# One-hot blocks of the routing stage: three engines share the work anew, and the gather list gets its own signal

## Chip, cores and metric

The kernel runs on one core of a Trainium2 chip. The metric is device microseconds of one execution; the median of three runs stands for the kernel.

## What is computed

A graph layer followed by a mixture of experts over 3125 tokens of 256 features. The change lies in the second part, between the choice of two experts for each token and the experts' matrix products:

```python
logits = xt @ Wr + br                                # 8 experts
probs = jax.nn.softmax(logits, axis=-1)
top_p, top_idx = jax.lax.top_k(probs, 2)
weights = top_p / top_p.sum(axis=-1, keepdims=True)
h = gelu(einsum('end,edh->enh', xe, W1) + b1)        # xe: normalised tokens
y = einsum('enh,ehd->end', h, W2) + b2
out = sum over the two chosen experts of weight * y
```

The reference computes every expert for every token; the kernel computes the two that are chosen, so it must first make a list that says which token lies in which slot.

## The kernel before, in words

The tokens lie in NT = 25 tiles of 128 (a token is a partition of a tile). Each token has two choices, so there are 2 * NT = 50 entries per partition. SC = 56 slot tiles of 128 slots take them, grouped by expert. In lines 1664 to 1752 VectorE works out the softmax, the two choices and, for each of the 50 entries, a slot position; it splits the position into `lane` (position modulo 128) and `tile_of` (position over 128), in `lt16` as 16-bit floats.

Then the list is turned round, from "entry to slot" to "slot to entry", by matrix products with one-hot blocks. For entry n:

- `LO[:, n, :]` (128 wide) is 1 where the slot's lane is this entry's lane, else 0: the lane block.
- `V2[:, 1, n, :]` (56 wide) first is 1 where the slot tile is this entry's tile (the tile block), and is then multiplied by `iota_p`, the partition's number, which is the token's place in its tile.
- `V2[:, 0, n, :]` (56 wide) is the tile block times n + 1, the entry's number.
- TensorE adds `LO[:, n, :]` (transposed) times `V2[:, :, n, :]` over the 50 entries into `Q[2]` (line 1120). Each slot then holds the number of its entry and the place of its token.

The work goes in five parts of PART = 10 entries. VectorE makes the lane blocks of the first three parts (LO_DVE = 3, line 1761, 1280 elements per partition in one instruction), all tile blocks (line 1763, 560 elements), and both products (lines 1766 and 1768). GpSimd makes the lane blocks of the last two parts, one instruction for each of 20 entries (line 605). TensorE waits for `s_onehots` (VectorE's part is done) and, in the last two parts, for `s_lanes` (GpSimd's).

After its five parts VectorE makes the records (lines 1770 to 1783: which expert each slot tile belongs to), then waits for `s_perm`, the end of TensorE's 50 products, and turns `Q[2]` into two lists: `gidx`, the rows to gather (line 1794), and `sidx`, the rows to scatter to (line 1801). Only then does it signal `s_routed`, for which GpSimd, ScalarE, TensorE and VectorE itself wait. GpSimd copies two indices (line 616) and issues two indirect DMAs (line 621) for each pair of slot tiles; TensorE transposes what lands (line 1134), ScalarE copies the transposes (line 840), and the loop over the experts' products begins (lines 1149 and 1166).

Everything is written out by hand: each engine runs its own program in order, and semaphores order them. `link` makes VectorE wait for its own last instruction. `A`, `R` and `small` are large buffers that hold many things: `V2`, `lt16`, `lane` and the lists' working values lie in `A`, `LO` in `R`, `iota_p` in `small`, the lists and records in `route`, `Q[2]` in `ph`.

Of the kernel before, what the change touches and what calls it, by code (L numbers as in the profile page):

```python
# [5 lines left out]
P = 128  # L6
F32, F16, I32 = mybir.dt.float32, mybir.dt.float16, mybir.dt.int32
# [13 lines left out]
PART = 10  # L21
LO_DVE = 3
SLOT_ROWS = 256
# [6 lines left out]
def build_gnn_moe(nc, x, src, dst, gcn_W, gcn_b, lin_W, lin_b, gate_W, gate_b, bn_gamma, bn_beta,  # L30
# [60 lines left out]
    with ExitStack() as ctx:  # L91
# [3 lines left out]
        def sem(name):  # L95
            return ctx.enter_context(nc.semaphore(name))
# [136 lines left out]
        LO = R[:, 0:NT * P].bitcast(F16).rearrange("p (t n) -> p t n", n=P)  # L233
        V2 = A[:, 0:2 * NT * SC].bitcast(F16).rearrange("p (v t n) -> p v t n", v=2, n=SC)
        lt16 = A[:, 22 * 256 + 64:22 * 256 + 64 + 2 * NT].bitcast(F16).rearrange("p (v t) -> p v t", v=2)
        wts = route[:, 0:2 * NT].rearrange("p (k t) -> p k t", k=2)
# [39 lines left out]

        s_const0, s_const, s_pads, s_ident = sem("const0"), sem("const"), sem("pads"), sem("ident16")
        s_edges, s_xlast, s_par, s_gcnw, s_linw = (sem(n) for n in ("edges", "xlast", "par", "gcnw", "linw"))
# [36 lines left out]
        s_b2 = sem("b2")  # L315
        s_lanes = sem("lanes")
        s_xg = [sem(f"xg{i}") for i in range(4)]
# [67 lines left out]
        def ring_full(engine, sems):  # L385

            for i in range(4):
                engine.wait_ge(sems[i], 16 * ((NT - i + 3) // 4))
# [135 lines left out]
        def _(pool):  # L524
# [75 lines left out]
            pool.wait_ge(s_tri, 4)  # L600
            pool.wait_ge(s_lanes, 1)
            ring_full(pool, s_xh_st)
            for c in range(LO_DVE, 2 * NT // PART):
                for n in range(c * PART, (c + 1) * PART):
                    last = pool.tensor_scalar(LO[:, n, :], iota16, lane[:, n:n + 1], None, ALU.is_equal)  # L605
                last.then_inc(s_lanes, 1)


            pool.wait_ge(s_routed, 1)
            ring_full(pool, s_xh_st)  # L610

            def gather_x(n, i, count, first):

                if not first:
                    pool.wait_ge(s_xgT, n - 1)
                pool.tensor_copy(gi[:, 2 * i:2 * i + 2], gidx[:, ds(n * 2, 2)]).then_inc(s_gcopy, 1)  # L616
                pool.wait_ge(s_gcopy, count)
                pool.sem_inc(s_hold, 1)
                for h in range(2):
                    j = 2 * i + h  # L620
                    pool.indirect_dma_start(out=XGr[j], out_offset=None, in_=xn_dram[:, :],  # L621
                                            in_offset=bass.IndirectOffsetOnAxis(ap=gi[:, j:j + 1], axis=0)
                                            ).then_inc(s_xg[j], 16)
# [24 lines left out]
            for n in range(3):  # L648
                gather_x(n, n % 2, n + 1, n < 2)
            turn(0, True, U)  # L650
            with pool.Fori(1, NB - 2) as b:
# [6 lines left out]
        def _(act):  # L658
# [174 lines left out]


            act.activation(halfb, halfb, ACT.Gelu)
            act.wait_ge(s_routed, 1)

# [26 lines left out]
        def _(pe):  # L864
# [41 lines left out]
            pe.wait_ge(s_gcnw, 16)  # L906
            pe.wait_ge(s_ident, 1)

# [206 lines left out]
            for n in range(2 * NT):  # L1115
                if n % PART == 0:
                    pe.wait_ge(s_onehots, n // PART + 1)
                    if n // PART >= LO_DVE:
                        pe.wait_ge(s_lanes, 2 + n // PART - LO_DVE)
                mm = pe.matmul(Q[2][:, 0:2 * SC].rearrange("p (v t) -> p v t", v=2), LO[:, n, :], V2[:, :, n, :],  # L1120
                               start=(n == 0), stop=(n == 2 * NT - 1))
            mm.then_inc(s_perm, 1)


            pe.wait_ge(s_routed, 1)

# [64 lines left out]
        def _(dve):  # L1191
# [16 lines left out]
            dve.wait_ge(s_const, 8)  # L1208
            dve.tensor_copy(ident16[:], ident[:]).then_inc(s_ident, 1)
            dve.wait_ge(s_edges, 48)  # L1210
# [545 lines left out]

            dve.sem_inc(s_lanes, 1)  # L1757
            for c in range(2 * NT // PART):
                r = slice(c * PART, (c + 1) * PART)
                if c < LO_DVE:  # L1760
                    dve.tensor_tensor(LO[:, r, :], spread_to(lt16[:, 0, r], P),
                                      iota16.rearrange("p (a n) -> p a n", a=1).to_broadcast([P, PART, P]), ALU.is_equal)
                link(dve.tensor_tensor(V2[:, 1, r, :], spread_to(lt16[:, 1, r], SC),
                                       iota16[:, 0:SC].rearrange("p (a n) -> p a n", a=1).to_broadcast([P, PART, SC]),
                                       ALU.is_equal))
                link(dve.tensor_tensor(V2[:, 0, r, :], V2[:, 1, r, :], spread_to(iota16[:, c * PART + 1:(c + 1) * PART + 1], SC),
                                       ALU.mult))
                dve.tensor_scalar(V2[:, 1, r, :], V2[:, 1, r, :], iota_p, None, ALU.mult).then_inc(s_onehots, 1)

            ids = rt(18).rearrange("p t e -> p (t e)")[:, 0:SC]  # L1770
            spare_ids = rt(19).rearrange("p t e -> p (t e)")[:, 0:SC]
# [10 lines left out]
                              float(E - 1), None, ALU.min)  # L1782
            dve.tensor_scalar(records[:, 0, 0:2], ids[:, 0:2], float(E - 1), None, ALU.min)
            dve.wait_ge(s_perm, 1)
            v1, lane_s = Q[2][:, 0:SC], Q[2][:, SC:2 * SC]
            sf = [rt(16 + a).rearrange("p t e -> p (t e)")[:, 0:SC] for a in range(4)]
            slot_id = A[:, 21 * 256 + 64:21 * 256 + 64 + SC]
            filled, vi, vh, tok = sf
            link(dve.tensor_scalar(filled, v1, 0.0, None, ALU.is_gt))
            link(dve.tensor_scalar(vi.bitcast(I32), v1, -1.0, 0.0, ALU.add, ALU.max))  # L1790
            link(dve.tensor_scalar(vh.bitcast(I32), vi.bitcast(I32), 1, None, ALU.arith_shift_right))
            link(dve.tensor_copy(tok, vh.bitcast(I32)))
            link(dve.scalar_tensor_tensor(out=tok, in0=tok, scalar=float(P), in1=lane_s, op0=ALU.mult, op1=ALU.add))
            dve.tensor_copy(gidx, tok)
            link(dve.tensor_scalar(vh.bitcast(I32), vi.bitcast(I32), 1, None, ALU.bitwise_and))
            link(dve.tensor_copy(vi, vh.bitcast(I32)))
            link(dve.scalar_tensor_tensor(out=vi, in0=tok, scalar=2.0, in1=vi, op0=ALU.mult, op1=ALU.add))
            link(dve.tensor_tensor(vi, vi, slot_id, ALU.subtract))
            link(dve.tensor_tensor(vi, vi, filled, ALU.mult))
            link(dve.tensor_tensor(vi, vi, slot_id, ALU.add))  # L1800
            dve.tensor_copy(sidx, vi).then_inc(s_routed, 1)


            dve.wait_ge(s_b2, 16)
            dve.wait_ge(s_routed, 1)

# [80 lines left out]
```

## Time and profile before

| | us |
|---|---|
| median of 3 runs (851.26 to 851.93) | 851.7 |
| the profiled execution's own time | 852.5 |
| its span in the trace | 850.7 |

Busy time in the span: TensorE 691.0 us (81%), VectorE 530.0 (62%), ScalarE 388.4 (46%), GpSimd 333.8 (39%). The chain that ended last is 67% TensorE, 14% VectorE, 4% GpSimd and 4% ScalarE. An instruction's duration in the trace runs from its start to its end; the next one on the same engine may start a little before that.

### The profile page before, as it was taken

Reading aid. Unit: us, or ns where it says so; the run is one execution under the profiler, and the core shown is the slowest. Engines: PE = TensorE matmul, PEld = TensorE weight load, DVE = VectorE, ACT = ScalarE, POOL = GpSimd, SP = SyncE. Lnnn points to the kernel's source line nnn. Section 1 sums busy time; section 2 is a strip of 40 time slices with the busy share of each in tenths; the row PEclk is TensorE's granted clock in tenths of the full one; section 3 lists DMA queues with packets and bytes.
Section 4 is the critical chain, followed back from the end, with each engine's and each line's share of the span. In section 5 each row is a group of like instructions: output and inputs, shape, how many; then the busy total and the mean of one; then the engine's idle time right before and its main releaser. Section 6 shows DMA issues by size and latency. Waiting matters only on the chain.

```text
span 850.7 us, 19729 instructions
## 1 busy us (share of the span) xinstructions
PE 691.0 (81%) x6508; PEld 557.5 (66%) x6509; DVE 530.0 (62%) x1494; ACT 388.4 (46%) x746; POOL 333.8 (39%) x382
## 2 busy tenths in 40 slices
PE   4588999999999994936761189999999999999900
PEld 4365566666888884513761169999999999998800
DVE  6888877777888773789468524444444444444446
ACT  0685555554555552767450044444444444455400
POOL 1000776666777772420003733334343344443110
PEclk9999999999999997875555589999999999999965
DMA  8978544544677685912520011111111111111066
GB/s 279 362 250 268 168 147 156 159 150 141 217 230 247 214 259 184 344 50 74 205 74 0 6 45 39 52 48 45 49 44 49 49 49 49 49 51 39 15 234 243
DMA packets 60829, 113.41 MB, mean 133 GB/s; under 512 B 6835, under 2 KB 39895, under 8 KB 60378
## 3 DMA queue, kind: packets, MB, share of 16 engines
q1 hardware_dynamic: 47542, 76.82, 26.9%
q0 software_dynamic: 13056, 35.67, 13.1%
q8 instruction: 39, 0.64, 0.3%
q14 instruction: 28, 0.23, 0.1%
q10 hardware_dynamic: 164, 0.05, 0.0%
HBM read 87.02 MB, written 25.50 MB: 132 GB/s over the span
## 4 chain that ended last, share of the span: by engine, by line
PE 67%; DVE 14%; DMA 5%; POOL 4%; ACT 4%; issue 3%; SPq 1%; POOLq 0%; DVEq 0%; ACTq 0%
PE ph L1149 18%; PE ph L985 12%; PE pa L1166 9%; PE ph L1166 8%; PE pa L957 6%; PE pb L1015 3%; POOL R L605 2%; PE px L1025 2%; PE pb L1102 2%; DMA A<-expert_rows 2%; PE px L1134 2%; PE pa L924 1%; PE ph L969 1%; PE pa L1096 1%; DVE B L1624 1%
## 5 line engine op out<-in xcount | busy, mean ns | idle before, releaser
L552 POOL DMA_INDIRECT WALL<-message_table,route x160 | 170.5, 1066 | 121.4 <-DMA message_table<-WALL 51.8
L853 ACT ACTIVATE A<-ph,params,small 128x256 f32<-128x256 f32 (+1 forms) x256 | 121.8, 534 | 164.9 <-PE ph L1149 164.9
L1149 PE MATMUL ph<-A,WALL 128*128 128x256 f16 (+1 forms) x1536 | 188.6, 261 | 2.4 <-ACT A L840 1.3
L1829 DVE TENSOR_SCALAR A<-A,small 128x1024 f16<-128x1024 f32 (+1 forms) x64 | 43.3, 687 | 182.5 <-ACT A L853 182.5
L985 PE MATMUL ph<-WALL 128*128 128x160 f16 x1600 | 151.4, 232 | 4.0 <-ACT WALL L714 4.0
L1149 PEld LDWEIGHTS ph<-A,WALL 128*128 x1536 | 139.3, 98 | 20.4 <-issue 3.6
L985 PEld LDWEIGHTS ph<-WALL 128*128 128x128 f16 x1600 | 115.8, 97 | 48.7 <-issue 15.5
L714 ACT ACTIVATE WALL<-pa 128x500 f16<-128x500 f32 x128 | 74.8, 585 | 111.4 <-PE pa L957 111.1
L635 POOL DMA_INDIRECT expert_rows<-R,route x56 | 55.3, 987 | 171.3 <-DVE R L1815 162.2
L1166 PE MATMUL pa<-WALL,A 128*128 x672 | 91.8, 273 | 0.0
L1416 DVE TENSOR_SCALAR R<-WALL 128x500 f16<-128x500 f16 x256 | 91.4, 357 | 0.0
L1166 PE MATMUL ph<-WALL,A 128*128 x672 | 90.7, 273 | 0.8 <-DVE A L1833 0.8
L957 PE MATMUL pa<-R 128*128 128x500 f16 x256 | 76.3, 382 | 2.1 <-DVE R L1416 1.7
L1833 DVE SCALAR_TENSOR_TENSOR A<-A,small 128x1024 f16<-128x1024 f32 (+1 forms) x64 | 72.9, 1150 | 2.0
L1415 DVE TENSOR_SCALAR R<-WALL,src_lo 128x128 f16<-128x128 f16 x256 | 68.8, 269 | 8.1 <-PE pa L957 6.6
L1166 PEld LDWEIGHTS ph<-WALL,A 128*128 128x128 f16 x672 | 64.1, 98 | 8.6 <-issue 1.1
L1166 PEld LDWEIGHTS pa<-WALL,A 128*128 128x128 f16 x672 | 63.9, 98 | 7.6
L621 POOL DMA_INDIRECT R<-token_table,route x56 | 55.9, 998 | 32.3 <-POOL route L616 23.7
L1435 DVE TENSOR_TENSOR A<-A,ph 128x40 f32 x208 | 39.6, 190 | 30.0 <-PE ph L985 9.2
L840 ACT ACTIVATE A<-px 128x1024 f16<-128x1024 f16 x28 | 28.6, 1021 | 49.1 <-PE px L1134 49.1
L605 POOL TENSOR_SCALAR R<-A 128x128 f16<-128x128 f16 x20 | 20.1, 1024 | 62.4 <-DVEq L1757 62.4
L675 ACT ACTIVATE WALL<-WALL 128x1024 f32<-128x1024 f32 x32 | 33.6, 1049 | 18.6 <-DMA WALL<-in_L_ffn_W 18.6
(320 smaller groups left out, 921.5 us busy)
## 6 DMA issues: line engine op xcount, KB each, us to landing
WALL<-in_L_ffn_W SPq DMA_DIRECT2D x16, 1024.0 KB, 10.9
S<-in_L_ffn_W SPq DMA_DIRECT2D x32, 512.0 KB, 4.0
w_parts<-WALL SPq DMA_DIRECT2D x16, 512.0 KB
WALL<-w_parts SPq DMA_DIRECT2D x2, 4096.0 KB, 15.4
WALL<-in_x SPq DMA_DIRECT2D x8, 768.0 KB, 8.4
A<-expert_rows SPq DMA_DIRECT2D x6, 1024.0 KB, 8.1
message_table<-WALL SPq DMA_DIRECT2D x5, 640.0 KB, 8.7
token_table<-R SPq DMA_DIRECT2D x25, 128.0 KB, 1.7
```

The source lines that it names most:

```text
L552: pool.indirect_dma_start(out=GS[:, r, :], out_offset=None, in_=t_dram[:, :], in_offset=bass.IndirectOffsetOnAxis(ap=src_g[:, u * ROWS_G + ...
L621: pool.indirect_dma_start(out=XGr[j], out_offset=None, in_=xn_dram[:, :], in_offset=bass.IndirectOffsetOnAxis(ap=gi[:, j:j + 1], axis=0)). ...
L635: pool.indirect_dma_start(out=y_dram[:, :], out_offset=bass.IndirectOffsetOnAxis(ap=si[:, j:j + 1], axis=0), in_=Y[j], in_offset=None).the ...
L714: act.activation(ACH[i][:, :, j * WINDOW:(j + 1) * WINDOW], PA[j % 2][:, 0:CELLS].rearrange("p (h w) -> p h w", h=NT), ACT.Copy).then_inc( ...
L853: last = act.activation(HF[:, c * SLOT_ROWS + h * w:c * SLOT_ROWS + (h + 1) * w], UP[:, c % 4, h * w:(h + 1) * w], ACT.Gelu, bias=params[: ...
L957: last = pe.matmul(PA[j % 2][:, 0:CELLS], OHL[j % RING][b], OHC[j % RING][b], start=(b == 0), stop=(b == PAIR - 1))
L985: mm = pe.matmul(Z[i][:, m, 0:COLS], TT[:, t, v * D + m * P:v * D + (m + 1) * P], ACH[i][:, t, :], start=(t == 0 and v == 0), stop=(t == N ...
L1149: last = pe.matmul(UP[:, c % 4, h * rows:(h + 1) * rows], w[:, ds(e, 1), k, c * P:(c + 1) * P].rearrange("p a h -> p (a h)"), XT16[i][:, v ...
L1166: last = pe.matmul(DOWN[i][h][:, 0:D], hv[:, c * SLOT_ROWS + h * P:c * SLOT_ROWS + (h + 1) * P], w[:, ds(es[h % len(es)], 1), c, :].rearra ...
L1415: dve.tensor_scalar(OHL[j % RING][b], iota_l, src_lo[:, t:t + 1] if isinstance(t, int) else src_lo[:, ds(t, 1)], None, ALU.is_equal)
L1416: last = dve.tensor_scalar(OHC[j % RING][b], iota_c, cidx[:, t:t + 1] if isinstance(t, int) else cidx[:, ds(t, 1)], None, ALU.is_equal)
L1833: last = dve.scalar_tensor_tensor(out=lo, in0=f, scalar=shs[:, ds(e, 1)], in1=hi, op0=ALU.mult, op1=ALU.subtract)
```

## The change

- VectorE makes all tile blocks, now into a buffer of their own (`TILES`), and all lane blocks; GpSimd makes none.
- ScalarE, idle there before, makes the products. In the first three parts (NUM_ACT = 3) it multiplies each of the ten tile blocks by its entry's number, one instruction for each; in all five parts it multiplies the ten tile blocks by `iota_p` in one instruction. The product with the number in the last two parts stays on VectorE.
- `s_lanes` counts tile blocks and VectorE's two products: ScalarE waits for it. `s_products` counts ScalarE's parts: TensorE waits for it beside `s_onehots`, which now counts the lane blocks.
- VectorE signals `s_routed` a first time when `gidx` is written, then writes `sidx`, and makes the records after it; the second signal comes behind the records. GpSimd gathers three pairs of slot tiles after the first signal; its first scatter and the three other engines wait for the second.
- ScalarE's one Gelu of two columns, which loads the table for the loop, comes behind its products.
- One semaphore (`s_ident`) is given up; TensorE waits for `s_const` at 9 in its place.

```diff
-LO_DVE = 3
+NUM_ACT = 3
...
+        TILES = A[:, 11 * 256:11 * 256 + NT * SC].bitcast(F16).rearrange("p (t n) -> p t n", n=SC)
...
             pool.wait_ge(s_tri, 4)
-            pool.wait_ge(s_lanes, 1)
-            ring_full(pool, s_xh_st)
-            for c in range(LO_DVE, 2 * NT // PART):
-                for n in range(c * PART, (c + 1) * PART):
-                    last = pool.tensor_scalar(LO[:, n, :], iota16, lane[:, n:n + 1], None, ALU.is_equal)
-                last.then_inc(s_lanes, 1)
             pool.wait_ge(s_routed, 1)
             ring_full(pool, s_xh_st)
...
             for n in range(3):
                 gather_x(n, n % 2, n + 1, n < 2)
+            pool.wait_ge(s_routed, 2)
             turn(0, True, U)
...
+            for c in range(2 * NT // PART):
+                act.wait_ge(s_lanes, c + 1 if c < NUM_ACT else c + 1 + (c - NUM_ACT + 1))
+                if c < NUM_ACT:
+                    for n in range(c * PART, (c + 1) * PART):
+                        act.activation(V2[:, 0, n, :], TILES[:, n, :], ACT.Copy, scale=float(n + 1))
+                r = slice(c * PART, (c + 1) * PART)
+                act.activation(V2[:, 1, r, :], TILES[:, r, :], ACT.Copy, scale=iota_p).then_inc(s_products, 1)
             act.activation(halfb, halfb, ACT.Gelu)
-            act.wait_ge(s_routed, 1)
+            act.wait_ge(s_routed, 2)
...
                 if n % PART == 0:
                     pe.wait_ge(s_onehots, n // PART + 1)
-                    if n // PART >= LO_DVE:
-                        pe.wait_ge(s_lanes, 2 + n // PART - LO_DVE)
+                    pe.wait_ge(s_products, n // PART + 1)
...
-            pe.wait_ge(s_routed, 1)
+            pe.wait_ge(s_routed, 2)
...
-            dve.sem_inc(s_lanes, 1)
             for c in range(2 * NT // PART):
                 r = slice(c * PART, (c + 1) * PART)
-                if c < LO_DVE:
-                    dve.tensor_tensor(LO[:, r, :], spread_to(lt16[:, 0, r], P),
-                                      iota16.rearrange("p (a n) -> p a n", a=1).to_broadcast([P, PART, P]), ALU.is_equal)
-                link(dve.tensor_tensor(V2[:, 1, r, :], spread_to(lt16[:, 1, r], SC),
-                                       iota16[:, 0:SC].rearrange("p (a n) -> p a n", a=1).to_broadcast([P, PART, SC]),
-                                       ALU.is_equal))
-                link(dve.tensor_tensor(V2[:, 0, r, :], V2[:, 1, r, :], spread_to(iota16[:, c * PART + 1:(c + 1) * PART + 1], SC),
-                                       ALU.mult))
-                dve.tensor_scalar(V2[:, 1, r, :], V2[:, 1, r, :], iota_p, None, ALU.mult).then_inc(s_onehots, 1)
+                dve.tensor_tensor(TILES[:, r, :], spread_to(lt16[:, 1, r], SC),
+                                  iota16[:, 0:SC].rearrange("p (a n) -> p a n", a=1).to_broadcast([P, PART, SC]),
+                                  ALU.is_equal).then_inc(s_lanes, 1)
+                dve.tensor_tensor(LO[:, r, :], spread_to(lt16[:, 0, r], P),
+                                  iota16.rearrange("p (a n) -> p a n", a=1).to_broadcast([P, PART, P]), ALU.is_equal
+                                  ).then_inc(s_onehots, 1)
+                if c >= NUM_ACT:
+                    dve.wait_ge(s_lanes, c + 1 + (c - NUM_ACT))
+                    dve.tensor_tensor(V2[:, 0, r, :], TILES[:, r, :], spread_to(iota16[:, c * PART + 1:(c + 1) * PART + 1], SC),
+                                      ALU.mult).then_inc(s_lanes, 1)
...
+            dve.wait_ge(s_perm, 1)
...
+            dve.tensor_copy(gidx, tok).then_inc(s_routed, 1)
...
+            dve.tensor_copy(sidx, vi)
             ids = rt(18).rearrange("p t e -> p (t e)")[:, 0:SC]
...
-            dve.tensor_scalar(records[:, 0, 0:2], ids[:, 0:2], float(E - 1), None, ALU.min)
-            dve.wait_ge(s_perm, 1)
...
-            dve.tensor_copy(gidx, tok)
...
-            dve.tensor_copy(sidx, vi).then_inc(s_routed, 1)
+            dve.tensor_scalar(records[:, 0, 0:2], ids[:, 0:2], float(E - 1), None, ALU.min).then_inc(s_routed, 1)
...
             dve.wait_ge(s_b2, 16)
-            dve.wait_ge(s_routed, 1)
+            dve.wait_ge(s_routed, 2)
```

VectorE, from the start of the block to the end of part 3 (the fourth), before; `A<-A 128x560` is a tile block or a product, `R<-A 128x1280` a lane block:

```order
L1761 TENSOR_TENSOR R<-A 128x1280 [waits xh_st2,xh_st3,xh_st1,dve_chain,xh_st0]
L1763 TENSOR_TENSOR A<-A 128x560
L1766 TENSOR_TENSOR A<-A 128x560 [waits dve_chain]
L1768 TENSOR_SCALAR A<-A,small 128x560 [waits dve_chain]
...
L1763 TENSOR_TENSOR A<-A 128x560
L1766 TENSOR_TENSOR A<-A 128x560 [waits dve_chain]
L1768 TENSOR_SCALAR A<-A,small 128x560 [waits dve_chain]
```

and of the change (line 1759 a tile block, 1762 a lane block, 1767 a product with the number):

```order
L1759 TENSOR_TENSOR A<-A 128x560 [waits xh_st2,xh_st1,xh_st3,xh_st0,dve_chain]
L1762 TENSOR_TENSOR R<-A 128x1280
...
L1759 TENSOR_TENSOR A<-A 128x560
L1762 TENSOR_TENSOR R<-A 128x1280
L1767 TENSOR_TENSOR A<-A 128x560 [waits lanes]
```

The products and the waits for the instruction just before have left the first three parts; a lane block has come into the last two, and one product stays in each.

ScalarE, from the Exp of the softmax (line 832 before) to its first copy of transposed tokens (line 840 before, 841 now), before:

```order
L832 ACT_TABLE_LOAD
L832 ACTIVATE A<-A 128x200
L835 ACT_TABLE_LOAD
L835 ACTIVATE small<-small 128x2
L840 ACTIVATE A<-px 128x1024 [waits xgT,routed]
```

and of the change:

```order
L833 ACTIVATE A<-A 128x56 [waits lanes]
L833 ACTIVATE A<-A 128x56 x9
L835 ACTIVATE A<-A,small 128x560
...
L835 ACTIVATE A<-A,small 128x560 [waits lanes] x2
L836 ACT_TABLE_LOAD
L836 ACTIVATE small<-small 128x2
L841 ACTIVATE A<-px 128x1024 [waits xgT,routed]
```

The first three of these rows stand there three times, once for each of the first three parts; no table load comes between the Exp and the products, and the one for Gelu has moved behind them.

VectorE around its wait for the 50 products (`perm`), before; lines 1774 to 1783 make the records, 1794 the gather list, 1801 the scatter list:

```order
L1774 TENSOR_TENSOR A<-iota,A 128x896
...
L1783 TENSOR_SCALAR route<-A 128x2
L1789 TENSOR_SCALAR A<-ph 128x56 [waits perm]
...
L1794 CAST route<-A 128x56 [waits dve_chain]
...
L1801 CAST route<-A 128x56 [waits dve_chain]
```

and of the change:

```order
L1775 TENSOR_SCALAR A<-ph 128x56 [waits perm]
...
L1780 CAST route<-A 128x56 [waits dve_chain]
L1781 TENSOR_SCALAR A<-A 128x56
...
L1787 CAST route<-A 128x56 [waits dve_chain]
L1792 TENSOR_TENSOR A<-iota,A 128x896
...
L1801 TENSOR_SCALAR route<-A 128x2
```

The seven records' instructions have moved behind both lists. Line 1780 writes the gather list and gives the first signal, line 1787 the scatter list, line 1801 the last record and the second signal.

## Rows read from the trace of the kernel before

**Rows 1.** Busy time by stretch: us, busy and count by engine, granted clock, DMA share, GB/s.

```profile
440.00:491.00 51.00, 7.39 (x56) 5.76 (x57) 35.73 (x109) 1.85 (x3) 23.49 (x25) 0.50 0.02 5
491.00:767.00 276.00, 274.31 (x2652) 246.43 (x2651) 120.10 (x150) 128.28 (x237) 106.75 (x146) 0.99 0.15 47
```

**Rows 2.** Chain that ended last, 460 to 483 us: start, length, what.

```profile
461.06 11.78 POOL R L605 x9
...
473.73 7.49 POOL R L605 x11
...
481.35 1.10 PE ph L1120 x10
```

**Rows 3.** Timeline, 440 to 500 us: start, length, engine, line, idle before and releaser.

```profile
460.97 1.49 DVE L1761 TENSOR_TENSOR R<-A 128x1280 f16<-128x1280 f16 x1 [0.17 <-DVE A L1752]
...
462.38 0.73 DVE L1763 TENSOR_TENSOR A<-A 128x560 f16<-128x560 f16 x1
...
474.42 1.08 DVE L1774 TENSOR_TENSOR A<-iota,A 128x896 f32<-128x896 f32 x1
...
477.45 0.31 DVE L1783 TENSOR_SCALAR route<-A 128x2 int32<-128x2 f32 x1
...
482.48 0.22 DVE L1789 TENSOR_SCALAR A<-ph 128x56 f32<-128x56 f32 x1 [4.71 <-PE ph L1120]
...
483.68 0.19 DVE L1794 CAST route<-A 128x56 int32<-128x56 f32 x1
...
485.23 0.19 DVE L1801 CAST route<-A 128x56 int32<-128x56 f32 x1
485.48 0.18 POOL L616 COPY route<-route 128x2 int32<-128x2 int32 x1 [4.28 <-DVE route L1801]
486.58 1.06 POOL L621 DMA_INDIRECT R<-token_table,route  x1 [0.91 <-POOL route L616]
...
490.83 1.01 PE L1134 MATMUL px<-ident,R 128*128 128x128 f16 x8 [8.39 <-DMA R<-token_table,route]
```

**Rows 4.** Groups by line and shape, 440 to 500 us: busy us, mean ns, idle before.

```profile
L605 POOL TENSOR_SCALAR R<-A 128x128 f16<-128x128 f16 x20 | 20.1, 1024 | 62.4 <-DVEq L1757 62.4
...
L1761 DVE TENSOR_TENSOR R<-A 128x1280 f16<-128x1280 f16 x3 | 4.5, 1487 | 0.2 <-DVE A L1752 0.2
...
L1766 DVE TENSOR_TENSOR A<-A 128x560 f16<-128x560 f16 x5 | 3.8, 762 | 0.2
L1763 DVE TENSOR_TENSOR A<-A 128x560 f16<-128x560 f16 x5 | 3.7, 735 | 0.0
```

**Rows 5.** Groups by line and shape, ScalarE, whole span.

```profile
L809 ACT ACTIVATE R<-A,small 128x128 f32<-128x128 f32 x50 | 19.4, 479 | 0.8 <-DVE small L1613 0.8
L749 ACT ACTIVATE WALL<-S,R 128x1024 f16<-128x1024 f32 x16 | 18.2, 1140 | 0.0
...
L703 ACT ACTIVATE WALL<-pa,nst 128x256 f16<-128x256 f32 x25 | 11.9, 474 | 7.2 <-PE pa L924 7.2
...
L832 ACT ACTIVATE A<-A 128x200 f32<-128x200 f32 x1 | 0.4, 369 | 1.6 <-DVE A L1671 1.6
...
L835 ACT ACTIVATE small<-small 128x2 f32<-128x2 f32 x1 | 0.2, 203 | 0.0
```

**Rows 6.** Timeline of ScalarE, two places with short instructions back to back.

```profile
32.12 0.57 ACT L684 ACTIVATE nst<-ph,ones 64x25 f32<-64x25 f32 x2
...
378.43 3.96 ACT L809 ACTIVATE R<-A,small 128x128 f32<-128x128 f32 x10 [0.82 <-DVE small L1613]
```

**Rows 7.** GpSimd's first-layer gathers: the page's group (busy us, mean ns), then ns min/median/max.

```profile
L552 POOL DMA_INDIRECT WALL<-message_table,route x160 | 170.5, 1066 | 121.4 <-DMA message_table<-WALL 51.8
...
L552 POOL DMA_INDIRECT WALL<-message_table,route x160: 940/948/1979, 84.7 to 323.2; - x160
```

**Rows 8.** The last weight load: its issue on the SP queue, and its landing.

```profile
399.09 0.33 SPq L473 DMA_DIRECT2D WALL<-w_parts  x1
...
WALL<-w_parts SPq DMA_DIRECT2D x2, 4096.0 KB, 15.4
```

More of the change, by code:

```diff
@@ L274, in dbc @@
             return DB0[:, c0 * CH:c1 * CH] if c1 <= 5 else R[:, (c0 - 5) * CH:(c1 - 5) * CH]
-        s_const0, s_const, s_pads, s_ident = sem("const0"), sem("const"), sem("pads"), sem("ident16")
+        s_const0, s_const, s_pads = sem("const0"), sem("const"), sem("pads")
         s_edges, s_xlast, s_par, s_gcnw, s_linw = (sem(n) for n in ("edges", "xlast", "par", "gcnw", "linw"))
@@ L315, in build_gnn_moe @@
         s_b2 = sem("b2")
-        s_lanes = sem("lanes")
+        s_lanes, s_products = sem("lanes"), sem("products")
         s_xg = [sem(f"xg{i}") for i in range(4)]
@@ L906, in _ @@
             pe.wait_ge(s_gcnw, 16)
-            pe.wait_ge(s_ident, 1)
+            pe.wait_ge(s_const, 9)
             for s in range(NT + 3):
@@ L1208, in _ @@
             dve.wait_ge(s_const, 8)
-            dve.tensor_copy(ident16[:], ident[:]).then_inc(s_ident, 1)
+            dve.tensor_copy(ident16[:], ident[:]).then_inc(s_const, 1)
             dve.wait_ge(s_edges, 48)
@@ new lines, in _ @@
+            dve.wait_ge(s_perm, 1)
+            v1, lane_s = Q[2][:, 0:SC], Q[2][:, SC:2 * SC]
+            sf = [rt(16 + a).rearrange("p t e -> p (t e)")[:, 0:SC] for a in range(4)]
+            slot_id = A[:, 21 * 256 + 64:21 * 256 + 64 + SC]
+            filled, vi, vh, tok = sf
+            link(dve.tensor_scalar(filled, v1, 0.0, None, ALU.is_gt))
+            link(dve.tensor_scalar(vi.bitcast(I32), v1, -1.0, 0.0, ALU.add, ALU.max))
+            link(dve.tensor_scalar(vh.bitcast(I32), vi.bitcast(I32), 1, None, ALU.arith_shift_right))
@@ new lines, in _ @@
+            link(dve.tensor_copy(tok, vh.bitcast(I32)))
+            link(dve.scalar_tensor_tensor(out=tok, in0=tok, scalar=float(P), in1=lane_s, op0=ALU.mult, op1=ALU.add))
+            dve.tensor_copy(gidx, tok).then_inc(s_routed, 1)
+            link(dve.tensor_scalar(vh.bitcast(I32), vi.bitcast(I32), 1, None, ALU.bitwise_and))
+            link(dve.tensor_copy(vi, vh.bitcast(I32)))
+            link(dve.scalar_tensor_tensor(out=vi, in0=tok, scalar=2.0, in1=vi, op0=ALU.mult, op1=ALU.add))
+            link(dve.tensor_tensor(vi, vi, slot_id, ALU.subtract))
@@ L1770, in _ @@
+            link(dve.tensor_tensor(vi, vi, filled, ALU.mult))
+            link(dve.tensor_tensor(vi, vi, slot_id, ALU.add))
+            dve.tensor_copy(sidx, vi)
             ids = rt(18).rearrange("p t e -> p (t e)")[:, 0:SC]
@@ L1782, in _ @@
                               float(E - 1), None, ALU.min)
-            dve.tensor_scalar(records[:, 0, 0:2], ids[:, 0:2], float(E - 1), None, ALU.min)
-            dve.wait_ge(s_perm, 1)
[L1785 to L1793, printed above, removed]
-            dve.tensor_copy(gidx, tok)
[L1795 to L1800, printed above, removed]
-            dve.tensor_copy(sidx, vi).then_inc(s_routed, 1)
+            dve.tensor_scalar(records[:, 0, 0:2], ids[:, 0:2], float(E - 1), None, ALU.min).then_inc(s_routed, 1)
             dve.wait_ge(s_b2, 16)
-            dve.wait_ge(s_routed, 1)
+            dve.wait_ge(s_routed, 2)
             def result(n, es, b, i, first):
```

## The prediction

> **What bounds the kernel now.** First I read the busy time by stretch. From 491 us on TensorE is busy for 274.31 of 276.00 us; in the 51 us ahead of it, for 7.39 us, and no other engine fills that stretch alone [rows 1]. So it is a chain of handovers between engines, and whatever ends it sooner starts the full stretch sooner. Its granted clock is 0.50, the 1.2 GHz level, so matmuls there are priced from rows of this stretch.
>
> Next, the chain that ended last. From 461.06 us it runs through GpSimd's lane blocks: 9 in 11.78 us, then 11 in 7.49 us, up to 481.22, and only then come TensorE's last ten products, 1.10 us [rows 2]. One block takes 1.3 us while VectorE works beside it and 0.7 us after VectorE has ended. The timeline says the same: VectorE is through with its blocks and starts on the records at 474.42, is done with those at 477.76, and waits 4.71 us for the products [rows 3]. After them come two lists (482.48 to 485.42); GpSimd starts when the second is written (485.48), and TensorE's first transposes start at 490.83, 5.41 us after the signal [rows 3].
>
> **The change, part by part.** All times are those of the profiled execution (852.5 us, span 850.7).
>
> *VectorE's blocks.* Five tile blocks at 0.735 us, five lane blocks at 1.487, two products at 0.762 [rows 4] are 3.68 + 7.44 + 1.52 = 12.63 us. Instructions that do not wait for one another start 0.08 us before the end of the last: 460.97 + 1.49 is 462.46, but the next started at 462.38 [rows 3]. Eleven such steps take off 0.9 us. So VectorE, starting at 460.97 as before, ends its last product at **472.70**. Compared with before it gives away five products with `iota_p` and three with the number, and takes two lane blocks. I do not count on VectorE being faster without GpSimd beside it.
>
> *ScalarE's products.* The wide one (560 elements, one pointer operand) lies between 474 ns at 256 and 1140 ns at 1024 [rows 5]: 474 + 304 x 666 / 768 = 738 ns, say 0.74. No row shows a 56-wide one with a constant factor. Between 203 ns at 2 columns and 369 at 200 [rows 5] it takes 203 + 54 x 166 / 198 = 248 ns by itself. In a row of ten, 128-wide ones of 479 ns followed each other every (3.96 - 0.48) / 9 = 0.387 us, an overlap of 0.09 [rows 5, 6]; that gives 0.16 us for each of ours. But two 25-wide ones took 0.57 us, 0.29 each, with no overlap [rows 6]. I take 0.16, from the row with a run of ten on SBUF data, and keep 0.29 and 0.387 as upper ends. A part is then 10 x 0.16 + 0.65 (0.74 less the overlap) = 2.25 us. The first tile block is there at 461.73, so three parts end at 468.5, and from then on ScalarE waits for VectorE: the fourth and the fifth wide product follow VectorE's own product with the number. The last starts at 472.72 and ends at **473.46**. Any spacing up to x with 461.73 + 30x + 4 x 0.65 = 472.72, x = 0.28 us, costs nothing, because VectorE's blocks cover it; if they did not, each 0.1 us of spacing would cost 3 us. Below, too, there is nothing to gain: VectorE sets the end.
>
> The Trainium skill, page "ScalarE: Activation LUTs", section "What ACT_TABLE_LOAD costs", gives 186 ns plus 0.833 ns a column for constant operands, about 93 ns for each pointer, and an overlap of 93 ns: by it ours would follow every 0.14 us, and the sum would be the same. The run of ten agrees with it; the 25-wide pair does not.
>
> *TensorE and the list.* From the last block's end to VectorE's first instruction on the sums it took 482.48 - 481.22 = 1.26 us [rows 2, 3], and that stays: products of four parts are done by then. The chain of the lists starts at 473.46 + 1.26 = **474.72** in place of 482.48: **7.76 us** gained. The extra semaphores, the moved Gelu with its table load (it ends before the lists are ready) and `s_const` for `s_ident` I cost at nothing: TensorE and ScalarE wait there anyway.
>
> *The first signal.* It comes with line 1794's end (483.87) in place of line 1801's (485.42): **1.55 us** gained [rows 3]. The list is ready at 474.72 + 1.39 = 476.11, and transposes could start 5.41 us later, at 481.52.
>
> *The second signal.* VectorE goes on for 485.42 - 483.87 = 1.55 us on the scatter list and 477.76 - 474.42 = 3.34 us on the records, to 481.00. TensorE waits for both: 481.00 lies 0.52 us inside the gather. Behind the wait stand only transposes that lack their data. GpSimd's third gather waits for those transposes anyway.
>
> *Gathers beside VectorE.* Before, VectorE was idle while the first pair was issued; now it is busy nearly all the time. A gather of the first layer, issued while VectorE was mostly busy, took 948 ns at the median, 1979 at most and 1066 on average over 160 [rows 7]. I take the 0.12 us between mean and median for each of two, **0.25 us** lost; the ends are 0 and 2 x 1.03 = 2.06 us.
>
> **Sum:** 7.76 + 1.55 - 0.25 = 9.06 us. TensorE's full stretch starts that much earlier and nothing later runs by the clock on the wall: the last weight load was issued at 399.09 and takes 15.4 us [rows 8]. 852.5 - 9.06 = 843.4 for an execution like the profiled one. The median before was 851.7, 0.8 below it, so I forecast **842.6 us**.
>
> **Rivals.**
>
> 1. *ScalarE becomes the bound.* With x over 0.28 us its third part ends too late for the rest. For it: the 25-wide pair at 0.29 (0.3 us lost, 842.9) and the 0.387 of the 128-wide run (30 x 0.107 = 3.2 us lost, 845.8). Against: that run had two pointer operands and 72 columns more. Chance of losing over 1 us: 0.10.
>
> 2. *The gathers are held up by VectorE.* For it: GpSimd's lane blocks nearly doubled beside VectorE [rows 2]. Against: the median of the gathers [rows 7]. At 2.06 us for the pair the time is 844.4; if GpSimd got nothing done until VectorE ends at 481.00, the transposes would start at 486.4, and the time be 847.3. Chance 0.12. The Trainium skill, page "SBUF — State Buffer", section "Who interferes with whom", speaks against this order of work: casts and `tensor_scalar` on VectorE can hold a port pair that GpSimd needs for writing descriptors, for the whole instruction. VectorE's ones here last 0.2 to 0.3 us, so by that rule the loss stays small; the lane blocks agree that GpSimd is held up, no row shows it for descriptors.
>
> 3. *The second signal is what TensorE waits for.* If VectorE's 6.28 us from the sums to the last record stretch by more than 0.52 us, the rest is lost one for one; a whole 1.55 us lost beside the 0.25 is 844.2. For it: GpSimd now works beside it. Against: beside GpSimd's blocks VectorE's tile blocks averaged 735 ns [rows 4], and its three lane blocks 1487, with no late ones that would lift the mean over the 1.49 of the first [rows 3]. Chance 0.05.
>
> 4. *Slower than before.* Place: ScalarE's thirty short products. If each took 0.28 + 9.06 / 30 = 0.58 us or more, the gain is gone; at 0.65 the time is 853.7. It would need something that the profile shows nowhere, such as a drain after each change of the factor. Against it: none of the shorter ones shown [rows 5] is over 0.48 us. Chance 0.02.
>
> 5. *The change does not do what it says.* The stretch ahead could turn out to wait for something else that is not made earlier. The only other thing for which the transposes wait is the weight load, done 60 us before [rows 8]. Then 851.7. Chance 0.02.
>
> **How the numbers follow.** My forecast has 0.69; the rivals 0.10, 0.12, 0.05, 0.02, 0.02. A measurement of this kernel tells 0.2%, 1.7 us, from no change. Rivals 1 to 3 leave the kernel faster by more than that, so faster is 0.96, same 0.02, slower 0.02. The range: below, no gather loss (842.3) and the runs' own spread of 0.4 us, with 0.8 more if the waits between engines come out shorter: 841.1. Above it takes in 2.06 us for the gathers, and 0.387 us of spacing without it: 846.0. Left out are the far ends of rivals 1 and 2, and rivals 4 and 5.
>
> **What would show it.** Right: no GpSimd work in the block; ScalarE's short products every 0.14 to 0.28 us; TensorE's last ten products ending about 7.8 us earlier; GpSimd's copy of the first indices about 1.5 us after VectorE starts on the sums; the transposes released by the gather. Wrong: the fourth wide product starting at once after the third part (rival 1), first gathers over 1.1 us (rival 2), transposes released by VectorE's last record (rival 3), or the last products ending after 479 us.

## The result, and the profile after

| | before | after |
|---|---|---|
| median, us (4 runs each, first comparison) | 851.48 | 839.93 |
| lowest to highest | 850.83 to 851.93 | 838.80 to 841.18 |
| the profiled execution's own time | 852.5 | 840.89 |
| its span in the trace | 850.7 | 839.1 |

The ratio is 0.9872 (95% interval 0.9853 to 0.9891): 11.6 us faster. Three of the four runs before are those behind the forecast's 851.7. The forecast was 842.6 us, 9.1 us faster, with a range down to 841.1. The time lies 1.2 us below that range. The sign was right; where the extra came from is the first question.

The chain of waits of the changed kernel, from the block's start (start, length, what):

```profile
458.93 0.74 DVE A L1759
459.68 1.40 DVE R L1762
...
469.95 0.67 DVE A L1767
470.61 0.02 issue
470.63 0.77 ACT A L835
471.40 0.14 issue
471.54 1.11 PE ph L1120 x10
```

GpSimd is gone from this stretch of it [rows 2]. VectorE's blocks follow one another without a gap from 458.93 to 470.61, then come one wide product on ScalarE and TensorE's last ten products. That is the order of things that the forecast had.

The timeline of the same stretch (start, length, engine, line; in brackets the idle time before it and what ended it) answers to [rows 3]:

```profile
458.93 0.74 DVE L1759 TENSOR_TENSOR A<-A 128x560 f16<-128x560 f16 x1
...
459.71 1.50 ACT L833 ACTIVATE A<-A 128x56 f16<-128x56 f16 x10 [20.33 <-DVE A L1759]
...
461.11 0.75 ACT L835 ACTIVATE A<-A,small 128x560 f16<-128x560 f16 x1
...
472.67 0.22 DVE L1775 TENSOR_SCALAR A<-ph 128x56 f32<-128x56 f32 x1 [2.07 <-PE ph L1120]
...
474.18 0.18 POOL L609 COPY route<-route 128x2 int32<-128x2 int32 x1 [76.63 <-DVE route L1780]
...
475.26 1.02 POOL L614 DMA_INDIRECT R<-token_table,route  x1 [0.90 <-POOL route L609]
...
478.39 0.16 DVE L1801 TENSOR_SCALAR route<-A 128x2 int32<-128x2 f32 x1
...
479.48 1.01 PE L1134 MATMUL px<-ident,R 128*128 128x128 f16 x8 [6.85 <-DMA R<-token_table,route]
```

Ten short products take 1.40 us to the start of the wide one: one every 0.14 us. GpSimd copies its first indices 1.51 us after VectorE starts on the sums, VectorE's last record ends at 478.55, and the gather, not the record, releases the transposes at 479.48.

The groups by line and shape, 455 to 500 us (busy us, mean ns, idle before), beside [rows 4]:

```profile
L1762 DVE TENSOR_TENSOR R<-A 128x1280 f16<-128x1280 f16 x5 | 7.4, 1485 | 0.0
...
L833 ACT ACTIVATE A<-A 128x56 f16<-128x56 f16 x30 | 4.5, 235 | 20.3 <-DVE A L1759 20.3
...
L835 ACT ACTIVATE A<-A,small 128x560 f16<-128x560 f16 x5 | 3.8, 752 | 3.9 <-DVE A L1767 3.9
L1759 DVE TENSOR_TENSOR A<-A 128x560 f16<-128x560 f16 x5 | 3.7, 738 | 0.0
...
L1767 DVE TENSOR_TENSOR A<-A 128x560 f16<-128x560 f16 x2 | 1.5, 738 | 0.0
```

Now set both traces side by side, but count from the block's start. From there to the first transposes it took 490.83 - 460.97 = 29.86 us before [rows 3] and takes 479.48 - 458.93 = 20.55 us now: **9.31 us** gained, which is 7.76 + 1.55, the forecast's two gains. The rest of the 11.6 us in these two executions is elsewhere: the block starts 2.04 us earlier, though nothing ahead of it was meant to change, and after the transposes 0.25 us are gained.

### The profile page after: what moved, and what is told of

It reads as the page before. It is cut to its first block, busy times and chain, and to the rows that moved or that the text cites. A ratio compares the mean times of both kernels' runs of the same rounds, so it can differ in the third digit from the quotient of the medians.

```text
span 839.1 us, 19739 instructions
## 1 busy us (share of the span) xinstructions
PE 690.2 (82%) x6508; PEld 557.3 (66%) x6509; DVE 528.5 (63%) x1488; ACT 396.7 (47%) x781; POOL 313.8 (37%) x362
## 4 chain that ended last, share of the span: by engine, by line
PE 68%; DVE 16%; DMA 5%; ACT 4%; issue 3%; POOL 2%; SPq 0%; DVEq 0%; ACTq 0%; POOLq 0%
PE ph L1149 18%; PE ph L986 12%; PE pa L1166 9%; PE ph L1166 8%; PE pa L958 6%; PE pb L1016 3%; DMA A<-expert_rows 3%; PE px L1026 2%; PE pb L1103 2%; PE px L1134 2%; PE pa L925 1%; PE ph L970 1%; DVE B L1624 1%; PE pa L1097 1%; ACT WALL L708 1%
## 5 line engine op out<-in xcount | busy, mean ns | idle before, releaser
L609 POOL COPY route<-route 128x2 int32 (+1 forms) x28 | 5.8, 208 | 78.2 <-DVE route L1780 76.6
```

## Experiments

Two theories for those 2 us. **A, chance:** executions of one kernel differ ahead of the block, and the profile before was a late one. **B:** the change does something there too. Further runs test the terms of the sum.

### Both kernels again, unchanged

Label e1 is the kernel before. 

> The kernel before, unchanged, profiled and timed a second time. In the first profiles VectorE's block of one-hots started at 460.97 us before and at 458.93 after the change, though nothing ahead of it was meant to move; from that start to TensorE's first transposes of tokens it took 29.86 us before and 20.55 after (9.31 less). Theory A (chance): the 2.0 us ahead of the block are DMA landings that differ from one execution to the next; then this kernel's ratio to itself is 1.000 within 0.1%, and the block's start in this profile may lie anywhere from 459 to 462. Theory B (the change did it): the block starts at 461 again, within 0.3 us.

Measured: 849.96 us (12 runs), ratio to the kernel before 0.9992 (0.9978 to 1.0005). Its timeline at the three places:

```profile
457.63 1.49 DVE L1761 TENSOR_TENSOR R<-A 128x1280 f16<-128x1280 f16 x1 [0.17 <-DVE A L1752]
...
479.14 0.22 DVE L1789 TENSOR_SCALAR A<-ph 128x56 f32<-128x56 f32 x1 [4.71 <-PE ph L1120]
...
487.49 1.01 PE L1134 MATMUL px<-ident,R 128*128 128x128 f16 x8 [8.39 <-DMA R<-token_table,route]
```

The block of the unchanged kernel starts at 457.63, 3.3 us earlier than in its first profile and ahead of the changed kernel's. From there to the transposes it is 29.86 us, to the hundredth what it was. Theory B's start (461) did not come again; 457.63 lies outside theory A's 459 to 462 as well, so the starts scatter more than A had allowed for.

Label e2 is the changed kernel. 

> The changed kernel, unchanged, timed beside the kernel before on one chip. Theory A: the gain is that of the block alone, 9.3 us (ratio 0.989), and its block starts anywhere from 457 to 461 us. Theory B: the gain is 11.5 us (ratio 0.9865), and the block starts at 459 again, within 0.3 us. Both: 20.5 us from the block's start to the first transposes.

Measured: 840.14 us (5 runs) against 850.34 (23 runs of the kernel before, 847.66 to 852.65), ratio 0.9868 (0.9848 to 0.9888). Block's start 458.82, 20.52 us to the transposes. Taken by themselves these numbers are nearer to theory B (ratio 0.9865, start at 459 again) than to theory A (0.989): A's ratio lies just outside the interval, and its range of starts (457 to 461) takes in B's.

Later, for the rest that the traces leave open, both a third time. Label e9 is the changed kernel. 

> The changed kernel a third time. From the block's start to the first transposes it must be 20.5 us again. What is open is the rest: the traces give 9.3 us for the block, the medians so far 10.2 and 11.6. If the remainder is chance, the gain here is 9.3 us (ratio 0.9890) within about 1 us and all runs together move towards 9.3; if there is another 1 us in the change, 10.3 (0.9878) again.

Measured: 840.65 us (4 runs) against 850.29 (17 runs), ratio 0.9897 (0.9882 to 0.9912): 9.6 us, nearer to the 9.3 of chance than to 10.3.

Label e10 is the kernel before. 

> The kernel before a third time, on the same chip: 29.86 us from the block's start to the first transposes, and the block's start anywhere from 456 to 461 us, if executions of one kernel differ ahead of the block; at 461 again if the first profile was typical. Ratio to itself 1.000 within 0.2%.

Measured: 848.90 us (12 runs, 847.25 to 851.87), ratio 0.9990 (0.9978 to 1.0002).

What six profiles say, in us, all read from the timelines (the middle columns count from the block's start):

| profile | block's start | VectorE starts on the sums | GpSimd's first copy | first transposes | from there to the end |
|---|---|---|---|---|---|
| before | 460.97 | 21.51 | 24.51 | 29.86 | 359.9 |
| e1, before | 457.63 | 21.51 | 24.52 | 29.86 | 359.4 |
| e10, before | 459.26 | 21.51 | 24.51 | 29.88 | 359.3 |
| after | 458.93 | 13.74 | 15.25 | 20.55 | 359.6 |
| e2, after | 458.82 | 13.74 | 15.25 | 20.52 | 360.3 |
| e9, after | 459.15 | 13.73 | 15.25 | 20.52 | 358.8 |

Inside the block every execution is alike to 0.03 us. Ahead of it the kernel before varies by 3.3 us and its mean start (459.3) is 0.3 us from the changed kernel's (459.0); behind it there is no trend. Four kernels below change nothing ahead of the block, and their profiles say the same: with e4 (456.58) the kernel before starts its block at 458.6 on average over four profiles, with e3, e5 and e6 (459.92, 459.29 and 457.94) the changed kernel at 459.0 over six. So no earlier start goes with the change: B falls for the traces, and the 2.04 us of the first pair go with the executions and not with the change. What makes executions differ there is another question; a later section comes back to it.

The gain that the traces show is 9.33 us, a ratio of 0.9890. Of the three intervals the first and the third hold it, the second ends 0.0002 short of it. Taken together, the 64 runs of the kernel before in the two comparisons of this section (e1 and e10 included) have a mean of 850.06 us and the nine of the changed kernel 840.40: 9.7 us, give or take some 0.9 us (an estimate from their scatter). That agrees with 9.33; a rest of up to about 1 us in the change is neither shown nor excluded.

### The early signal, from both sides

Label e3 undoes it in the changed kernel:

```diff
-            dve.tensor_copy(gidx, tok).then_inc(s_routed, 1)
+            dve.tensor_copy(gidx, tok)
...
-            dve.tensor_copy(sidx, vi)
+            dve.tensor_copy(sidx, vi).then_inc(s_routed, 1)
```

> The change with one part undone: the first signal of the lists comes with the scatter list, as before, not with the gather list. My forecast's second term says 1.55 us slower than the changed kernel: first transposes 6.8 us after VectorE starts on the sums in place of 6.8 less 1.55, i.e. 8.4 against 6.8 us. The rival (the second signal, 0.9 us ahead of the gather's landing, is near enough to hide part of it) says no loss here either, since a later gather only moves away from it. If the early signal is worth nothing, 0.

Measured: 842.86 us, ratio 0.9902 (0.9884 to 0.9920); 22.81 us from the block's start to the transposes, 2.3 us more than with the early signal, not 1.55. (From VectorE's start on the sums it is 9.08 against 6.81 us, where the text has 8.4 against 6.8.) The timeline shows the other 0.7:

```profile
476.51 1.08 DVE L1792 TENSOR_TENSOR A<-iota,A 128x896 f32<-128x896 f32 x1
476.72 0.92 POOL L609 COPY route<-route 128x2 int32<-128x2 int32 x1 [78.19 <-DVE route L1787]
...
478.53 1.00 POOL L614 DMA_INDIRECT R<-token_table,route  x1 [0.90 <-POOL route L609]
...
482.73 1.01 PE L1134 MATMUL px<-ident,R 128*128 128x128 f16 x8 [9.12 <-DMA R<-token_table,route]
```

GpSimd's copy of two indices, 0.18 to 0.20 us elsewhere in this stretch, takes 0.92 and ends at 477.64, just behind the records' TENSOR_TENSOR (477.59). With the early signal the copy is done before that instruction begins. The Trainium skill, page "SBUF — State Buffer", section "Who interferes with whom", says that a VectorE instruction with two SBUF inputs contends with a GpSimd instruction that reads SBUF, and calls this contention an exclusive lock. This trace agrees, with 0.92 us. The changed kernel's own trace has the other case:

```profile
475.55 1.08 DVE L1792 TENSOR_TENSOR A<-iota,A 128x896 f32<-128x896 f32 x1
...
476.84 1.08 DVE L1795 TENSOR_REDUCE A<-A 128x56 f32<-128x896 f32 x1
477.55 0.19 POOL L609 COPY route<-route 128x2 int32<-128x2 int32 x1
```

The copy for the second pair falls inside a TENSOR_REDUCE of the same length, which has one input, and takes 0.19 us. And the first gather (475.26 to 476.28, above) runs beside the same TENSOR_TENSOR and is not lengthened.

Label e4 puts the early signal alone into the kernel before:

```diff
-            dve.tensor_copy(gidx, tok)
+            dve.tensor_copy(gidx, tok).then_inc(s_routed, 1)
...
-            act.wait_ge(s_routed, 1)
+            act.wait_ge(s_routed, 2)
...
+            pool.wait_ge(s_routed, 2)
             turn(0, True, U)
```

(TensorE and VectorE wait for 2 likewise.) 

> The kernel before with the early signal alone (records still ahead of the lists, lane blocks still on GpSimd): gather list signalled first, second signal with the scatter list. Expected 1.55 us faster than before (ratio 0.998), and with the late signal's result the two terms add: the block 7.8, the signal 1.55. If the gathers suffered from VectorE's work beside them, less than 1.55.

Measured: 848.24 us (12 runs) against 850.34, ratio 0.9977 (0.9964 to 0.9990). The block's start and the first transposes are

```profile
456.58 1.49 DVE L1762 TENSOR_TENSOR R<-A 128x1280 f16<-128x1280 f16 x1 [0.17 <-DVE A L1753]
...
484.97 1.01 PE L1135 MATMUL px<-ident,R 128*128 128x128 f16 x8 [6.92 <-DMA R<-token_table,route]
```

28.39 us apart, 1.47 less than the 29.86. The term is right where the records lie ahead of the lists. In the changed order the same signal is worth 2.3 us, because without it the records would get in GpSimd's way.

### Dearer short products on ScalarE

```diff
-                        act.activation(V2[:, 0, n, :], TILES[:, n, :], ACT.Copy, scale=float(n + 1))
+                        act.activation(V2[:, 0, n, :], TILES[:, n, :], ACT.Identity, bias=iota[:, 0:1], scale=iota[:, n + 1:n + 2])
```

> The change with dearer short products on ScalarE: each takes its factor and a zero bias by pointer operands (Identity in place of Copy), the values are the same. In the changed kernel's profile the short ones followed each other every 0.14 us, and a part took 2.05 us, just VectorE's pace. With two pointers I expect 0.42 us for one and one every 0.33 us (the spacing of the 128-wide run with two pointers, 0.387 us, less 72 columns). My forecast's rule (nothing is lost up to a spacing of 0.28 us, then 30 times the excess): 30 x 0.05 = 1.5 us slower from the block's start to the first transposes, 22.0 against 20.5 us; ScalarE's three parts end at about 12.5 us after the block's start. If the products are covered anyway: 20.5. If VectorE's work slows beside them: more than 22.5.

Measured: 842.50 us against 850.17 (11 runs), ratio 0.9908 (0.9892 to 0.9924); 22.49 us from the block's start to the transposes, 2.0 us more than the changed kernel. The chain has changed hands:

```profile
460.07 3.35 ACT A L833 x10
463.42 0.65 ACT A L835
464.07 3.24 ACT A L833 x10
467.31 0.65 ACT A L835
467.97 3.24 ACT A L833 x10
471.21 0.66 ACT A L835
471.87 0.14 issue
472.00 2.97 PE ph L1120 x30
```

Thirty products at 418 ns, one every (3.35 - 0.42) / 9 = 0.326 us: the spacing as expected, and ScalarE is now what ends last. So there is a limit, as the forecast has it, and the changed kernel at 0.14 us is well inside. The loss is 0.5 us above the expected 1.5, and the last row says why: three wide products now come 0.65 us apart, but TensorE needs 0.99 us for each part's ten (2.97 / 3), so the last three parts queue up on TensorE. The rule for the limit lacked that. By this run the limit is not 0.28 us but about 0.326 - 2.0 / 30 = 0.26 us of spacing (an estimate; no run lies near it).

### All products on ScalarE

```diff
-NUM_ACT = 3
+NUM_ACT = 5
```

> The change carried on: ScalarE makes all products (NUM_ACT = 5), VectorE only the tile and lane blocks. If VectorE's blocks set the end, as my forecast has it, VectorE ends its last lane block 10.4 us after the block's start in place of 11.7, ScalarE (2.05 us a part, started by the tile blocks) its last product at 11.1 us in place of 12.4 to 12.5: 1.3 us faster than the changed kernel, 19.2 us from the block's start to the first transposes. If ScalarE were the bound already: no faster, or slower.

Measured: 839.04 us against 850.17, ratio 0.9875 (0.9857 to 0.9892); 19.25 us to the transposes, 1.3 less than the changed kernel, as worked out. The end of the block in its timeline (the block started at 457.94):

```profile
466.81 1.48 DVE L1762 TENSOR_TENSOR R<-A 128x1280 f16<-128x1280 f16 x1
466.93 1.49 ACT L833 ACTIVATE A<-A 128x56 f16<-128x56 f16 x10
...
468.33 0.74 ACT L835 ACTIVATE A<-A,small 128x560 f16<-128x560 f16 x1
...
469.22 1.09 PE L1120 MATMUL ph<-A,R 128*128 128x112 f16 x10 [0.96 <-ACT A L835]
```

VectorE's last lane block and ScalarE's last short products now end within 0.13 us of each other. The two products left on VectorE cost the change 1.3 us: ScalarE's wide products of the last two parts waited for them (the 3.9 us of idle time of line 835 above). They need only the tile blocks; but TensorE has no wait of its own for VectorE's two products and gets them through ScalarE's signal, which therefore has to come behind them. Whether a wait of TensorE for those products would give back part of the 1.3 us was not tried.

### The weight load ahead of the token table's stores

Where do executions of one kernel part? Comparing VectorE's instructions one by one, the kernel before in e1 draws ahead of its first profile by 0.3 us at 20 us (the first loads land), by 0.5 more at 331 (the last gathers land), by 1.4 between 345 and 352, and by 1.1 at 414. For the third, the busy time by stretch (us, busy by engine, granted clock, DMA share, GB/s) of the first profile

```profile
340.00:344.00 4.00, 2.62 (x4) 1.52 (x5) 4.00 (x9) 3.69 (x6) 0.00 (x0) 0.50 0.91 292
344.00:348.00 4.00, 4.00 (x9) 2.06 (x8) 2.66 (x6) 0.91 (x2) 0.76 (x1) 0.62 1.10 351
```

and of e1

```profile
340.00:344.00 4.00, 3.47 (x6) 1.92 (x7) 4.00 (x9) 2.83 (x5) 0.00 (x0) 0.58 0.96 332
344.00:348.00 4.00, 4.00 (x13) 2.29 (x12) 2.15 (x5) 2.71 (x5) 2.83 (x2) 1.00 1.09 350
```

shows TensorE's clock on its way from the lower level (1.2 GHz) to the full one (2.4 GHz): granted 0.62 between 344 and 348 us in one execution, 1.00 in the other. In the four microseconds ahead TensorE was busy for 2.62 us in the first and for 3.47 us in e1, on the same run of matmuls, begun earlier. That the clock makes these 1.4 us is read from the rows and not tested. The fourth is plain in the timeline of the changed kernel:

```profile
406.16 0.39 ACT L823 ACTIVATE R<-pa 128x256 f32<-128x256 f32 x1 [0.49 <-PE pa L1097]
412.15 0.42 ACT L819 ACTIVATE R<-R 128x256 f16<-128x256 f32 x1 [5.61 <-DMA token_table<-R]
```

ScalarE waits 5.61 us for the first 128 KB store of the token table. SP issued that store at 403.22 us, 5.2 us behind a 4 MB load (398.01 here; [rows 8] has the same load before). This has nothing to do with the change, but it sits on the same path:

```diff
-            sp.wait_ge(s_x2, NT)
-            load_w2(1)
...
             store_token(NT - 1, 0)
+            sp.wait_ge(s_x2, NT)
+            load_w2(1)
```

> The change with one other thing moved: the second load of the W2 halves (4 MB) is issued behind the 25 stores of the token table, not ahead of them. In all profiles so far the first store, issued 5 us behind that load, lands with it 9 to 10 us later, ScalarE waits 5.6 to 6.5 us for its buffer, and that landing is one of the places where executions of one kernel differ. If that load is what delays the stores: 5 to 6.5 us faster than the changed kernel, ScalarE's wait gone, and a smaller spread of the block's start. If the stores wait for something else (the ring of four buffers): no change. If the load, now issued at about 433 us, landed after the gather's data at 473, TensorE would wait for it; it takes 14 us, so it should not.

Measured: 836.63 us against 850.17, ratio 0.9844 (0.9828 to 0.9861). The block starts at 454.41, 4.6 us before the changed kernel's mean, and the DMA list of 396 to 448 us (issues, KB, us to landing) has

```profile
WALL<-w_parts SPq DMA_DIRECT2D x1, 4096.0 KB, 13.2
token_table<-R SPq DMA_DIRECT2D x25, 128.0 KB, 1.7
```

with the load issued at 431.54 and landed at 444.73, well ahead of the transposes at 474.97. ScalarE's wait is gone. The median of the stores does not tell the two kernels apart, it is 1.7 us in both; the longest does: 8.9 us in the changed kernel (the first store), 2.5 us here. From the first store's issue to the last it is 27.57 us (403.57 to 431.14) where the changed kernel's profile has 32.47 (403.22 to 435.69): 4.9 us, just short of the 5 to 6.5 expected. (The wait itself is 4.9 to 6.5 us in the ten profiles with the load ahead, not 5.6 to 6.5.) Against the changed kernel's median in e2, timed in another comparison, it is 3.5 us. One profile says nothing on the spread of the start.

Label e8 has both edits, all products on ScalarE and the load behind the stores. 

> The two edits together (all products on ScalarE, the W2 load behind the stores): if they are independent, the sum of both gains over the changed kernel, 6.3 to 7.8 us, about 833 us.

Measured: **834.08 us** against 850.17, ratio 0.9819 (0.9800 to 0.9838): 16 us faster than the kernel before and 6 us faster than the change (840.14 in e2). Block's start 453.21, 19.20 us to the transposes. Against e6, timed beside it, the load's move is worth 5.0 us here. The 6 us fall a little short of the 6.3 to 7.8 expected: the gains add to within the scatter of the runs, and this version beats both kernels.

## Why the prediction was wrong in its number, and right in most of its steps

- **The failed step is the base: "The median before was 851.7, 0.8 below it, so I forecast 842.6", and in the range "the runs' own spread of 0.4 us".** Both came from three runs within 0.7 us. In the later comparisons, 75 further runs of the kernel before lie between 847.25 and 852.65 us, with a median of 850.17. Off that base the same 9.06 us give 841.1, the lower end of the range. Of the 1.2 us from there to the measured 839.93, the gathers' term below is 0.25; about 0.4 is that the four runs of the first comparison lie below the nine later ones of the changed kernel (median 840.29); the other half microsecond no run here places. The profile hid the scatter too: the block's start "at 460.97 as before" is the latest of the ten profiles above, of either kernel.
- **What stays open about the base.** All four runs of the kernel before in the first comparison took over 850.8 us, where only 20 of those 75 lie. Four independent runs would do that about once in 200 times ((20 / 75) to the fourth power), so something that lasted over that comparison, such as the chip it ran on, is not excluded. The changed kernel's four runs there do not show it.
- **VectorE's blocks and the list.** Forecast: 13.75 us from the block's start to the sums (474.72 less 460.97); measured 13.74. Tile block 738 ns for 735, lane block 1485 for 1487, product 738 for 762 (a mean of three at 0.74 and two at 0.79 us), wide product 752 for 738.
- **ScalarE's short products.** Forecast 248 ns, one every 0.16 us; measured 235 ns, one every 0.14. The Trainium skill, page "ScalarE: Activation LUTs", section "What ACT_TABLE_LOAD costs", gives 186 + 0.833 x 56 = 233 ns with an overlap of 93: the trace agrees. The 25-wide pair at 0.29 us [rows 6] was not typical of such runs; why, no run here shows. Rival 1 falls; e5 shows that it is real at 0.33 us, and that its price there (30 times the excess over 0.28) left out TensorE's queue of 0.5 us.
- **The first signal.** Forecast 1.55 us; measured 1.47 alone (e4), 2.3 in the changed order (e3).
- **Gathers beside VectorE: mis-sized.** I took off 0.25 us; the first two gathers took 1.02 and 0.95 us against 1.06 and 0.95 before. Nothing is lost. Rival 2 falls for the gathers; in e3 VectorE does hold GpSimd up, but on the copy ahead of them. That VectorE holds up a gather itself no run here shows.
- **The second signal.** Forecast 0.52 us ahead of the gather's landing; measured 479.48 - 478.55 = 0.93: the records take 3.00 us for the 3.34 before, most of it in the last two (0.17 and 0.16 us for 0.34 and 0.31). Rival 3 falls.
- **Rivals 4 and 5** had no part. From the transposes on all six profiles lie between 358.8 and 360.3 us: the gain of the block goes through to the end.

## What to carry to other kernels

Where the chain runs from engine to engine, measure each change from a mark just ahead of it, and ask the whole time only for sign and rough size: here a median of three runs lay 1.5 us off that of the next seventy-five. An idle engine may take work at a worse price (ten short products take ScalarE 1.40 us, the same product took VectorE 0.76) so long as its pace stays below that of the engine that sets the end; here ScalarE's 2.05 us a part just matched VectorE's. And signal each list when it is written, but look at what then runs beside its reader.

## What the runs showed of the hardware that was not expected

- A copy of two integers on GpSimd took 0.92 us in place of 0.18 next to one VectorE TENSOR_TENSOR of 1.08 us (e3), while an indirect DMA issued beside the same TENSOR_TENSOR took 1.02 us, and the one behind it, beside a TENSOR_REDUCE, 0.95 (after; 1.06 and 0.95 with VectorE idle, before).
- A store of 128 KB issued 5 us behind a 4 MB load by the same engine landed 8.9 us after its issue (403.22 to 412.13, after); with the load behind them no store took over 2.5 us, and the median was 1.7 (e7).
- Executions of one and the same kernel differed by 5.4 us (847.25 to 852.65). In the one pair of traces that was compared instruction by instruction they part where a DMA has just landed and where TensorE's granted clock rises to the full level (0.62 against 1.00 for the same 4 us), while the time from the block's start to the transposes repeated to 0.03 us.
